# Edge features of a graph MLP's first layer in row chunks of 128, 128 and 32 in place of three of 96

## The diff under test

The 288 rows of edge features are laid out as two full chunks of 128 rows (`o_in`: the 96 sums and the first 32 maxima; the 96 means and the next 32 maxima) and one of 32 (`o2r`: the last 32 maxima, held twice, in rows 0 to 31 and 32 to 63). The weights of the last 32 rows (`w0r`) are spread over the same two row ranges, the even 128-column pieces of the hidden layer in the first and the odd ones in the second. The hidden layer's sums lie in four banks (`hid_of`), even pieces in `hidA` or `hidB`, odd ones in `wide` or `misc`. `turn_max` has four matmuls with the identity in place of one transpose, and ScalarE copies the maxima with two instructions in place of one. There are two more loads of weights before the stage, and their waits are spaced differently.

```diff
-        w0e = part(KC * HID0, 3 * HID0, EF).rearrange("p (c h) -> p c h", c=3)
+        w0e = part(KC * HID0, 2 * HID0).rearrange("p (c h) -> p c h", c=2)
+        w0r = part((KC + 2) * HID0, HID0 // 2, 2 * WIN).rearrange("p (c n) -> p c n", n=P)
...
-        o1b = sb("o1b", [EF, P])
-        o2b = sb("o2b", [EF, P])
-        o3b = sb("o3b", [EF, P])
+        o_in = sb("o_in", [P, 2, P])
+        o1b, o3b = o_in[0:EF, 0, :], o_in[0:EF, 1, :]
+        o2r = sb("o2r", [2 * WIN, P])
...
+        def hid_of(half, c):
+            return (hid[half], wide if half == 0 else misc)[c % 2][:, c // 2 * P:(c // 2 + 1) * P]
...
-                      + [(w0e[:, c, :], t["W1"][D + c * EF:D + (c + 1) * EF, :]) for c in range(3)]
+                      + [(w0e[:, 0, :], t["W1"][D:D + P, :]),
+                         (w0e[0:EF, 1, :], t["W1"][D + 2 * EF:D + 3 * EF, :]),
+                         (w0e[EF:P, 1, :], t["W1"][D + P:D + P + WIN, :])]
+                      + [(w0r[j * WIN:(j + 1) * WIN, :, :], t["W1"][D + P + WIN:D + 2 * EF, :]
+                          .rearrange("r (c k n) -> r c k n", k=2, n=P)[:, :, j, :]) for j in range(2)]
...
-                sp.wait_ge(fine_used, 4 * n + 4)
+                sp.wait_ge(fine_used, 3 * n + 4)
...
-            def hidden(m, parts, first, last):
+            def hidden(m, parts, rest, first, last):
 
 
                 for half in range(2):
                     for c in range(HC0 // 2):
                         h = half * (HC0 // 2) + c
                         for n, (w, x) in enumerate(parts):
-                            mm = pe.matmul(hid[half][:, c * P:(c + 1) * P], w[:, h * P:(h + 1) * P], x,
-                                           start=(first and c == 0 and n == 0),
-                                           stop=(last and n == len(parts) - 1), skip_group_check=True)
+                            mm = pe.matmul(hid_of(half, c), w[:, h * P:(h + 1) * P], x,
+                                           start=(first and c < 2 and n == 0),
+                                           stop=False, skip_group_check=True)
                     if last:
+                        for c in range(HC0 // 2):
+                            rows = slice(c % 2 * WIN, (c % 2 + 1) * WIN)
+                            mm = pe.matmul(hid_of(half, c), w0r[rows, half * 2 + c // 2, :], rest[rows, :],
+                                           start=False, stop=True, skip_group_check=True)
                         mm.then_inc(hid_ps, 1)
 
             def turn_max(m):
 
                 pe.wait_ge(max_ready, m.i + 1)
                 wait(pe, o2_ready, m.i)
-                pe.transpose(maxb[0:EF, 0:P], max_n[m.par][:, :], ident[:, :]).then_inc(maxT_ps, 1)
+                for j in range(2):
+                    mm = pe.matmul(maxb[j * WIN:(j + 1) * WIN, 2 * P:3 * P], max_n[m.par][:, 2 * WIN:3 * WIN],
+                                   ident[:, :], start=True, stop=True)
+                for j in range(2):
+                    mm = pe.matmul(maxb[EF:P, j * P:(j + 1) * P], max_n[m.par][:, j * WIN:(j + 1) * WIN], ident[:, :],
+                                   start=True, stop=True)
+                mm.then_inc(maxT_ps, 1)
...
-                hidden(m, [(w0x[:, k, :], xT_b[m.par][:, k, :]) for k in range(KC)], True, False)
+                hidden(m, [(w0x[:, k, :], xT_b[m.par][:, k, :]) for k in range(KC)], None, True, False)
...
-                hidden(m, [(w0e[:, 0, :], o1b[:, :]), (w0e[:, 1, :], o2b[:, :]), (w0e[:, 2, :], o3b[:, :])],
-                       False, True)
+                hidden(m, [(w0e[:, c, :], o_in[:, c, :]) for c in range(2)], o2r, False, True)
...
             def maxima_in(m, fast):
                 wait(act, hid_ps, m.i * 2)
                 if fast:
                     act.wait_ge(maxT_ps, m.i + 1)
-                    act.activation(o2b[:, :], maxb[0:EF, 0:P], ACT.Copy).then_inc(o2_ready, 1)
+                    act.activation(o_in[EF:P, :, :], maxb[EF:P, 0:2 * P].rearrange("p (c n) -> p c n", c=2), ACT.Copy)
+                    act.activation(o2r[:, :], maxb[0:2 * WIN, 2 * P:3 * P], ACT.Copy).then_inc(o2_ready, 1)
...
-                    relu = act.activation(hT[:, c, :], hid[half][:, q * P:(q + 1) * P], ACT.Relu,
+                    relu = act.activation(hT[:, c, :], hid_of(half, q), ACT.Relu,
```

More of the change, by code:

```diff
@@ L52 @@
 SIGN_RING = 4
-W0_PIECES = D // P + 3 + 2 + 1
+W0_PIECES = D // P + 3 + 2 + 2 + 1
 ROWS_AHEAD = 14
@@ L1013, in sums_in @@
                 wait(act, mean_ready, m.i)
-                act.activation(o1b[:, :], out1T[:, bass.ds(m.i * P, P)], ACT.Copy).then_inc(o1_ready, 1)
+                act.activation(o1b, out1T[:, bass.ds(m.i * P, P)], ACT.Copy).then_inc(o1_ready, 1)
             def maxima_in(m, fast):
@@ L1019, in maxima_in @@
                     act.wait_ge(maxT_ps, m.i + 1)
-                    act.activation(o2b[:, :], maxb[0:EF, 0:P], ACT.Copy).then_inc(o2_ready, 1)
-                else:
-                    act.activation(o2b[:, :], out2T[:, bass.ds(m.i * P, P)], ACT.Copy).then_inc(o2_ready, 1)
+                    act.activation(o_in[EF:P, :, :], maxb[EF:P, 0:2 * P].rearrange("p (c n) -> p c n", c=2), ACT.Copy)
+                    act.activation(o2r[:, :], maxb[0:2 * WIN, 2 * P:3 * P], ACT.Copy).then_inc(o2_ready, 1)
+                else:
+                    for c in range(2):
+                        act.activation(o_in[EF:P, c, :], out2T[c * WIN:(c + 1) * WIN, bass.ds(m.i * P, P)], ACT.Copy)
+                    for j in range(2):
+                        o2 = act.activation(o2r[j * WIN:(j + 1) * WIN, :], out2T[2 * WIN:EF, bass.ds(m.i * P, P)],
+                                            ACT.Copy)
+                    o2.then_inc(o2_ready, 1)
             def copy_sums(s):
@@ L1513, in mean @@
                     by = cntT[:, bass.ds(m.i * P, P)]
-                tt(o3b[:, :], o1b[:, :], by, ALU.mult).then_inc(mean_ready, 1)
+                tt(o3b, o1b, by, ALU.mult).then_inc(mean_ready, 1)
             def moments(v, ready):
```

## What the kernel has to compute

```python
out1 = segment_sum(edge_attr, col)                 # 96 features per node
out2 = where(cnt > 0, segment_max(edge_attr, col), 0)   # 96
out3 = out1 / maximum(cnt, 1.0)                    # 96
h = concatenate([x, out1, out2, out3, u[batch]], axis=1)   # 256 + 288 + 64
h = relu(h @ W1 + b1) @ W2 + b2                    # W1: 608 x 1024, W2: 1024 x 256
x = _layernorm(x + (h + x))
```

## Where the time went without the edit

| what | value |
|---|---|
| time, median of 3 | 2182.59 us (2179.62 to 2184.16) |
| profiled execution, its own time | 2187.72 us |
| its span | 2185.9 us |
| TensorE matmul busy | 1955.1 us (89%) |
| VectorE busy | 1637.6 us (75%) |
| GpSimd busy | 1565.1 us (72%) |
| ScalarE busy | 508.7 us (23%) |
| stage 95 to 870 us: TensorE, VectorE, GpSimd busy | 732.57, 607.50, 587.60 us of 775 |
| granted TensorE clock there, share of full | 0.97 |

### One profiled run, no edit

How to read it: one execution, slowest core, us unless ns; L and a number is a source line. 1 busy time by engine, 2 the same in 40 slices (tenths; PEclk the granted TensorE clock), 3 DMA queues, 4 the chain that set the end, 5 groups by cost and what they waited for, 6 DMA issues and landing times.

```text
span 2185.9 us, 48524 instructions
## 1 busy us (share of the span) xinstructions
PE 1955.1 (89%) x18354; PEld 1760.3 (81%) x18354; DVE 1637.6 (75%) x2809; ACT 508.7 (23%) x1462; POOL 1565.1 (72%) x1426
## 2 busy tenths in 40 slices
PE   0178999999999999699999999999999999999996
PEld 0168989899998999588888888888878887888885
DVE  6767877787887886657777787777777777787674
ACT  6011222222222222212222222222222222222221
POOL 7687878787877772577777777677677777676770
PEclk9998999999999999899999999999999999999998
DMA  7576867677777884333333333333333333333330
GB/s 235 188 228 205 272 226 271 225 268 245 245 265 227 263 251 128 101 104 105 104 109 107 109 109 109 97 99 108 93 104 101 102 103 102 88 110 97 102 104 16
DMA packets 200271, 334.78 MB, mean 153 GB/s; under 512 B 58220, under 2 KB 152447, under 8 KB 200124
## 3 DMA queue, kind: packets, MB, share of 16 engines
q0 software_dynamic: 78208, 215.83, 32.8%
q1 hardware_dynamic: 114860, 110.54, 15.8%
q10 hardware_dynamic: 7056, 6.43, 0.9%
HBM read 386.88 MB, written 14.31 MB: 184 GB/s over the span
## 4 chain that ended last, share of the span: by engine, by line
PE 54%; DVE 20%; DVEq 9%; issue 6%; POOL 6%; DMA 3%; ACT 2%; SPq 0%; POOLq 0%; ACTq 0%
PE segB L866 18%; DVEq L1205 8%; PE hidA L745 7%; PE hidB L745 6%; PE zb L777 5%; PE segA L814 4%; POOL arena L667 4%; DVE arena L1492 3%; PE hidA L852 2%; PE hidB L852 2%; DMA arena<-attr_in,ell_idx 2%; PE segA L722 2%; PE maxb L894 2%; PE zb L882 2%; POOL arena L647 1%
## 5 line engine op out<-in xcount | busy, mean ns | idle before, releaser
L667 POOL DMA_INDIRECT arena<-x_d,src_t x896 | 913.5, 1019 | 376.7 <-issue 267.4
L647 POOL DMA_INDIRECT arena<-attr_in,ell_idx x392 | 554.0, 1413 | 149.2 <-issue 96.9
L866 PEld LDWEIGHTS segB<-by_node,x_sb 128*128 128x128 f32 x4312 | 491.0, 192 | 19.3 <-issue 12.6
L866 PE MATMUL segB<-by_node,x_sb 128*128 128x128 f32 x4312 | 497.5, 276 | 3.8 <-ACT by_node L1096 3.7
L1492 DVE TENSOR_TENSOR arena<-arena 128x3072 f32<-128x3072 f32 x98 | 250.5, 2557 | 39.5 <-DMA arena<-attr_in,ell_idx 35.6
L777 PE MATMUL zb<-first_layer,hT 128*128 128x256 f32 x784 | 179.6, 382 | 6.0 <-ACT hT L1036 6.0
L777 PEld LDWEIGHTS zb<-first_layer,hT 128*128 128x128 f32 x784 | 146.6, 192 | 24.7 <-issue 6.2
L852 PE MATMUL hidA<-arena 128*128 128x98 f32 x848 | 118.7, 285 | 26.3 <-DVE arena L1430 20.9
L852 PEld LDWEIGHTS hidA<-arena 128*128 128x128 f32 x848 | 108.5, 198 | 39.5 <-issue 21.7
L1096 ACT ACTIVATE by_node<-hidA 128x392 f32<-128x392 f32 x176 | 87.9, 499 | 199.8 <-PE hidA L852 199.8
L1395 DVE TENSOR_TENSOR arena<-arena,segA 128x320 f32 x28 | 13.7, 488 | 155.1 <-PE segA L825 154.8
(11 more groups left out here) (224 smaller groups left out, 3664.2 us busy)
## 6 DMA issues: line engine op xcount, KB each, us to landing
arena<-attr_in SPq DMA_DIRECT2D x98, 768.0 KB
arena<-x_d,src_t POOLq DMA_INDIRECT x896
arena<-attr_in,ell_idx POOLq DMA_INDIRECT x392
xT_b<-xT_in SPq DMA_DIRECT2D x49, 128.0 KB
xn_b<-x_in SPq DMA_DIRECT2D x49, 128.0 KB
x_d<-x_sb ACTq DMA_DIRECT2D x49, 128.0 KB, 7.1
y_out_d<-onehot SPq DMA_DIRECT2D x49, 128.0 KB
rinv_b<-rinv_d SPq DMA_DIRECT2D x49, 48.0 KB
```

Of the source, the lines that this page charges most:

```text
L647: pool.indirect_dma_start(ell[s.par][:, j * CHUNK * EF:(j + 1) * CHUNK * EF], None, t["attr"], bass.IndirectOffsetOnAxis(ap=ell_idx[s.par] ...
L667: pool.indirect_dma_start(gath[g][:, c, :], None, x1_d, bass.IndirectOffsetOnAxis(ap=src_t[s % 2][:, g * COLS + c:g * COLS + c + 1], axis= ...
L866: mm = pe.matmul(aggb[:, k * P:(k + 1) * P], x1_sb[:, q, k * P:(k + 1) * P], adj[:, q, :], start=(q == order[0] and k == 0), stop=(q == or ...
```

## A guess before measuring

TensorE was taken to bound the first stage, VectorE and GpSimd close behind; 0.89 - 0.3 - 0.35 = 0.2 us a step, at most 12 us over 49 steps, about 7 counting others' bounds, gave 2176 us, between 2154 and 2197.

## Measured

Change in run time: +1.0%.

The kernel with the change takes 2207.07 us (2201.46 to 2212.14), against 2184.16 us (2179.62 to 2188.26) for the kernel before on the same chip: ratio 1.0101, 95% interval 1.0076 to 1.0127. It is slower by about 23 us. The profiled execution has a span of 2210.3 us, 24.4 more than before.

The account below looks back on a forecast made before the run.

Parts of the forecast that it names:

- Where the change acts: First stage, 49 steps of about 15 us: TensorE busy 199.13 of 200 us, VectorE 164.63 and GpSimd 159.72 close behind.
- what TensorE gives up or gains counts in part only: First stage: one stretch's chain of waits goes over a 4.78 us gather and VectorE's maxima; at most 12 us becomes about 7.
- The gain of the edge part: Edge part: 16 full matmuls plus 8 in pairs cost as much as 20 of 24, saving 4 x 0.22 = 0.89 us a step.
- The sum: Each first-stage step: 0.89 saved, less 0.3 for turning and 0.35 for waiting, net 0.2 us faster.
- The strongest way to the other side: Edge part: weight loads don't overlap, pairs save only 0.3 us; 0.35 us more a step, about 2195 us; slower given 0.26.
- The cost of turning and copying the maxima: Before the edge matmuls: four two-pass matmuls for one transpose, +0.3 us, and two ScalarE copies, +0.35; 0.65 us a step.
- the wait on ScalarE's second copy: Ahead of the edge matmuls: copies end some 0.4 us later against the matmuls hiding them, so TensorE stands still about 0.35 us.

## Looking back

### Why the prediction was wrong

The prediction was 2176 us, faster than 2182.59; measured were 2207.07 us against 2184.16, slower by 1.0%.

**Where the change acts.** It was said that TensorE paces the first stage, with VectorE and GpSimd close behind. That held. Undisturbed steps grew from 14.83 to 15.56 us, and the stretches of TensorE that the change touches grew by as much: about 0.84 us for turning the maxima and what lies around it, less 0.11 for the edge part. It was also said that what TensorE gives up or gains counts in part only. Of the 33 us that 45 steps of 0.73 us more would add, the profiled execution shows 18: in the kernel before, more steps had a late gather that stalled VectorE and then TensorE, after which the clock was at its lower level.

**The gain of the edge part: the step that failed.** It was said that the 8 matmuls of 32 rows, run in pairs in two row ranges, save four slots of 0.22 us, 0.89 us a step. With the edge part alone the step was 0.11 us shorter. The sum had 0.24 us less a step (0.89 - 0.65), and 0.73 more was measured: 0.78 of that miss lies here and 0.19 in the cost of turning and copying. The pairs do run together. This is the timeline of the kernel after, around one group of four such matmuls, which is four pairs of records:

```profile
512.04 0.53 PEld L754 LDWEIGHTS wide<-o_in,first_layer 128*128 128x128 f32 x4
...
512.69 0.37 PE L760 MATMUL hidA<-o2r,first_layer 32*128 32x128 f32 x1
...
512.70 0.37 PE L760 MATMUL wide<-o2r,first_layer 32*128 32x128 f32 x1
...
512.90 0.27 PE L760 MATMUL hidA<-o2r,first_layer 32*128 32x128 f32 x1
...
513.13 0.27 PE L760 MATMUL hidA<-o2r,first_layer 32*128 32x128 f32 x1
...
513.33 0.71 PE L754 MATMUL hidB<-o_in,first_layer 128*128 128x128 f32 x4
```

Two matmuls in different row ranges start 0.01 us apart, and the next pair 0.11 to 0.21 us later. But the change of shape costs time. The four full records before would be through at about 512.49 (such a group of four takes 0.44 to 0.45 us, from 512.04), and the first pair starts at 512.69: 0.20 us. The second record of a pair comes 0.21 us behind the first and not 0.11: 0.10 us. And the next full matmul comes 0.20 us behind the last pair and not 0.11: 0.09 us. That is 0.39 us for each excursion from full matmuls to row ranges and back, 0.78 for the two of a step, and 0.89 - 0.78 is the 0.11 measured. With both excursions made one, ahead of the full edge matmuls, the step was 0.56 us shorter: the 0.39 of one excursion and most of the other's 0.20 on the way in, which there falls into a wait for ScalarE. The Trainium skill, TensorEngine Tiling (Array Packing), Key Properties, says that changing the tiling mode drains TensorE; the gap of 0.20 us agrees. The prediction took the 64 records of the 32-column sums (1.53 us together) as evidence for the pairs, and there one change is spread over 64.

**The strongest way to the other side** was priced at 2195 us: pairs that save only a third, 0.3 us, because weight loads don't overlap, and so a loss of 0.35 us a step. The small saving came (0.11), the reason didn't: the loads of a pair start 0.01 us apart. The loss was 0.73.

**The cost of turning and copying the maxima.** It was put at 0.65 us a step: 0.3 for four matmuls in place of one transpose, 0.35 for the wait on ScalarE's second copy. With this part alone, and 24 edge matmuls of 96 rows as before, the step was 0.84 us longer and the kernel 2206.30 us, ratio 1.0104. This is the main cause of the measured outcome: it carries the whole loss. In the trace of the kernel after, the x part before it (the matmuls with the 256 rows of x) is 0.19 us longer, by a gap at its end, ahead of the first 32-column matmul. The four matmuls take 0.57 us from their first load to the next group's, with a gap of 0.20, in place of 0.11. The rest up to the edge matmuls, the four turned sums and a wait for ScalarE, differs between neighbouring steps. Two neighbouring steps before, and then two after (weight loads; the second line of each pair is the first edge load):

```profile
715.68 0.54 PEld L734 LDWEIGHTS segB<-select,z 128*96 128x96 f32 x4
716.39 0.30 PEld L745 LDWEIGHTS hidA<-o1b,first_layer 96*128 96x128 f32 x2 [0.16 <-issue]
...
730.54 0.54 PEld L734 LDWEIGHTS segB<-select,z 128*96 128x96 f32 x4
731.18 0.30 PEld L745 LDWEIGHTS hidA<-o1b,first_layer 96*128 96x128 f32 x2
```

```profile
681.00 0.52 PEld L743 LDWEIGHTS segB<-select,z 128*96 128x96 f32 x4 [0.20 <-issue]
681.84 0.52 PEld L754 LDWEIGHTS hidA<-o_in,first_layer 128*128 128x128 f32 x4 [0.32 <-issue]
...
696.54 0.52 PEld L743 LDWEIGHTS segB<-select,z 128*96 128x96 f32 x4 [0.20 <-issue]
697.43 0.52 PEld L754 LDWEIGHTS hidA<-o_in,first_layer 128*128 128x128 f32 x4 [0.38 <-issue]
```

That is 0.71 and 0.64 us before and 0.84 and 0.89 after, 0.19 more on average. The three terms (0.19, 0.46 and 0.19) make the 0.84. So turning cost 0.65 us and not 0.3: the passes were about right and the two gaps were again missing. The wait was priced too high: it cost 0.2 us more and not 0.35, because TensorE had stood still there for 0.10 to 0.16 us before too, until the old copy ended.

**That its place is what costs** is shown by turning the maxima ahead of the x part, right behind the 32-column sums: all the same work, 2183.50 us, ratio 1.0001 (0.9985 to 1.0017), steps 0.65 us shorter than in the change. There the 32-column matmuls follow other 32-column matmuls, and the copies are long done when the edges need them. How the 0.65 us splits was read from traces, not isolated by a run: about 0.32 for the wait (from the group ahead of the edge matmuls to them, 0.87 us on average down to 0.55), 0.19 for the gap ahead of the four matmuls, and 0.13 for the gap behind them (the four add 0.44 us there, 1.90 from the first sum to the x part in place of 1.46, against 0.57). The four PSUM banks cost nothing that shows: full matmuls start 0.11 us apart before and after, and the two parts of the change, each measured with the banks, add up to the whole (0.84 - 0.11 = 0.73).

### What to carry to other kernels

Count the change from full matmuls to ranges of 32 rows or columns, and back, as an instruction with a price. Before splitting a few matmuls over such ranges, subtract that price (here 0.39 us an excursion, against 0.22 us saved for each pair of float32 matmuls), put the excursions together, and place them next to matmuls that already use the same ranges, or behind a wait that is there anyway. A layout that packs a product better also changes who prepares its operands: look at what hid the old copy, and issue the preparation early enough that the new one is hidden too. Each of the two reorderings alone, the early turning (2183.50 us) and the joined row-range matmuls (2187.21 us), brought the kernel back to about the time before; both together were not run.

### What the runs showed of the hardware

- From full matmuls to four pairs of records in two row ranges and back: about 0.39 us for the way in and out. Matmuls of 32 columns behind others of 32 columns: no gap (with the maxima turned right behind the sums, they start 1.35 us after the first of the 64 records, which take 1.53).
- From 128 columns to 96 and back to 128 no such gap shows. In the kernel before, 16 loads of 128 columns take 1.79 us to the first load of 96, which is 0.11 each, and the next group follows 0.11 later:

```profile
512.58 1.87 PEld L745 LDWEIGHTS hidB<-xT_b,first_layer 128*128 128x128 f32 x16
514.37 0.13 PEld L755 LDWEIGHTS maxb<-ident,max_n 128*96 128x96 f32 x1
...
514.48 0.54 PEld L734 LDWEIGHTS segB<-select,z 128*96 128x96 f32 x4
```

- Matmuls in different row ranges with 128 columns of weights start 0.01 us apart in groups of four pairs, and their loads too; in the variant with eight pairs in a row it was up to 0.04. The Trainium skill, TensorE: Matmul & The Clock Gate, The mechanism, puts the starts of such tiles about 4 ns apart; the groups of four, in a trace with steps of 0.01 us, agree.
- After TensorE had stood still for 3.08 us, the granted clock was at its lower level (0.52 and 0.50 in two stretches of 3 us), with DMA at 1.06 and 0.62 of its time. With that wait of 3 us the step was over 6 us longer.
